# Two attention layers in one kernel: a new opening, paced stack pieces, scores 16 steps ahead, and maxima moved inside SBUF

## The edit

AHEAD goes from 14 to 16. The four 32x32 blocks of the split maxima are transposed into 32 rows of 128, and one transfer of ScalarE's queue writes them from there into q_tile, at step 1 of the group before; the scratch tensor in DRAM is gone, and the extra rows of q_tile lie elsewhere (the order of the stack's parts is new with it). SyncE issues the pieces of a stack at set steps. In the opening the tiles are zeroed by VectorE (one half of k_tile) and ScalarE (the other three halves), VectorE masks the first queries from PSUM, and the units of passes 1 and 2 come between the first scores. The edge rows have new places, and the sums of a group are taken at step 1 instead of 2. Left out of the diff are the part of SyncE's loop for layer 1, which is paced in the same manner, and moves by a step or two of some GpSimd work.

```diff
-AHEAD = 14
+AHEAD = 16
...
-    UNITS0 = {0: (("V", 0, 2),), 4: (("V", 1, 2),), 6: (("Q", 0, 3),), 8: (("Q", 1, 3),),
+    UNITS0 = {2: (("V", 0, 2),), 4: (("V", 1, 2),), 6: (("Q", 0, 3),), 8: (("Q", 1, 3),),
...
+                    tile, edges = (q_tile, q_edges) if i == 6 else (k_tile, k_edges)
+                    if m < B:
+                        dst, src, rows = tile[31:P:32, par, hs], edges[0][m], 4
+                    else:
+                        dst, src, rows = tile[15:P:16, par, hs], edges[1][m - B], 8
+                    sp.dma_start(dst.bitcast(F32), src.unsqueeze(1).broadcast_to([rows, 4, T])).then_inc(stack_loaded[half, par], 16)
+
+            def stack_half(m, half, first=0, last=8):
+                for i in range(first, last):
+                    stack_part(m, half, i)
...
-            load_x(1)
...
+            load_x(1)
+            sp.wait_ge(edges_set, 2)
+            sp.wait_ge(mrow_step, 4)
+            sp.dma_start(q_edges[0], q_edge_sb[0]).then_inc(edges_stored, 16)
+            sp.dma_start(k_edges[0], k_edge_sb[0]).then_inc(edges_stored, 16)
             sp.wait_ge(tiles_set, 2)
-            stack_half(0, 0)
+            stack_half(0, 0, 0, 6)
+            sp.wait_ge(edges_stored, 32)
+            stack_half(0, 0, 6, 8)
             load_mask(1)
             stack_half(0, 1)
             load_x(2)
+            sp.wait_ge(edges_set, 5)
+            sp.wait_ge(mrow_step, 8)
+            for r in range(2):
+                sp.dma_start(q_edges[1][:, 4 * r:4 * r + 4], q_edge_sb[1]).then_inc(edges_stored, 16)
+                sp.dma_start(k_edges[1][:, 4 * r:4 * r + 4], k_edge_sb[1]).then_inc(edges_stored, 16)
+            sp.dma_start(w_o[:, :], wo0_t.rearrange("(c p) o -> p c o", p=P)).then_inc(wo_loaded, 16)
+            load_mask(2)
+            sp.wait_ge(tiles_odd_set, 2)
             stack_half(1, 0)
...
+                if m < B:
+                    stack = (m + 1, 1) if g == 0 else (m + 2, 0)
+                    step_reached(0)
+                    if stack[0] <= B or g == 0:
+                        stack_half(*stack, 0, 2)
+                    if g == 0 and m >= 2:
+                        store_x1(m - 2)
+                    step_reached(2)
                     if gg >= 1:
                         spread_sums(gg - 1)
-                        store_inv(gg - 1)
-                        load_inv(gg - 1)
-                    if m < B and g == 1:
+                    if stack[0] <= B or g == 0:
+                        stack_half(*stack, 2, 3)
+                        step_reached(3)
+                        stack_half(*stack, 3, 4)
+                    if g == 0:
+                        if m < B - 2:
+                            load_x(m + 4)
+                        elif m == B - 1:
+                            load_x(B + 2)
+                    step_reached(4)
+                    if stack[0] <= B or g == 0:
+                        stack_half(*stack, 4, 5)
+                    if g == 0 and m >= 1:
+                        load_resid(m - 1)
+                    if g == 1:
                         if m < B - 3:
                             load_mask(m + 4)
                         elif m == B - 2:
                             load_mask(B + 1)
-                    if m >= B:
-                        if g == 0 and m + 2 < M:
+                    step_reached(5)
+                    if stack[0] <= B or g == 0:
+                        stack_half(*stack, 5, 8)
...
+            pool.memset(zero[:, :], 0.0).then_inc(zero_set, 1)
+            pool.memset(q_edge_sb[0][:, 1:4:2], 0.0).then_inc(edges_set, 1)
+            pool.memset(k_edge_sb[0][:, 1:4:2], -1.0).then_inc(edges_set, 1)
             split_x(0)
...
-            def store_max(gg):
-                act.wait_ge(max_t_done, gg + 1)
-                act.dma_start(max_rows[gg], max_t[:, :]).then_inc(max_stored, 16)
...
             def load_max(gg):
                 m, g = batch_of(gg)
                 par = m % 2
-                act.wait_ge(max_stored, 16 * (gg + 1))
-                if m < B:
-                    dst = q_tile[123:P:4, par, 4 * g:4 * g + 4].bitcast(F32)
-                    act.dma_start(dst.rearrange("a s (q b c) -> a (s q) b c", b=4, c=32),
-                                  max_rows[gg].rearrange("(b hl jq) c -> hl jq b c", b=4, hl=2)).then_inc(max_loaded, 16)
-                else:
-                    src = max_rows[gg].rearrange("(b ab hl pq) c -> ab hl pq b c", b=4, hl=2, ab=2)
-                    for ab in range(2):
-                        dst = q_tile[64 * ab + 59:64 * ab + 64:4, par, 2 * g:2 * g + 2].bitcast(F32)
-                        act.dma_start(dst.rearrange("a s (q b c) -> a (s q) b c", b=4, c=32), src[ab]).then_inc(max_loaded, 16)
+                act.wait_ge(max_t_done, gg + 1)
+                if gg > 0:
+                    act.wait_ge(t_full, 8 * gg - 7)
+                dst = q_tile[63:P:64, par, 4 * g:4 * g + 4] if m < B else q_tile[31:P:32, par, 2 * g:2 * g + 2]
+                act.dma_start(dst.bitcast(F32), max_t[:, gg % 2]).then_inc(max_loaded, 16)
...
+            act.wait_ge(zero_set, 1)
+            for tile, par, done in ((q_tile, 0, tiles_set), (k_tile, 1, tiles_odd_set)):
+                act.activation(tile[:, par].rearrange("p s t -> p (s t)"), zero[:, :].broadcast_to([P, SLOTS * T]), ACT.Copy).then_inc(done, 1)
+            for half in range(2):
+                high_q0(half, 0)
+                read_unit("Q", half, 0)
+            for half in range(2):
+                read_unit("V", half, 0)
+            act.activation(q_tile[:, 1].rearrange("p s t -> p (s t)"), zero[:, :].broadcast_to([P, SLOTS * T]), ACT.Copy).then_inc(tiles_odd_set, 1)
+            for half in range(2):
+                read_unit("Q", half, 1)
+            for half in range(2):
+                high_q0(half, 1)
+            for half in range(2):
+                read_unit("V", half, 1)
             load_max(0)
...
                     exponent(t)
-                    if s % 8 == 6 and gg + 1 < 6 * B:
+                    if s % 8 == 1 and gg + 1 < 6 * B:
                         load_max(gg + 1)
...
+            def mask_q0(half):
+                dve.wait_ge(mask_loaded, 16)
+                dve.wait_ge(proj_full["Q"], half + 1)
+                dve.tensor_tensor(raw_k[:, half], misc[:, :], mask_b[:, :], ALU.mult).then_inc(masked, 1)
...
-                dve.transpose(max_t[:, :], max_split[:, :]).then_inc(max_t_done, 1)
+                if gg > 1:
+                    dve.wait_ge(max_loaded, 16 * (gg - 1))
+                for b in range(4):
+                    done = dve.transpose(max_t[:, gg % 2, 32 * b:32 * b + 32], max_split[32 * b:32 * b + 32, :])
+                done.then_inc(max_t_done, 1)
...
-            dve.memset(k_tile[:].bitcast(F32), 0.0).then_inc(tiles_set, 1)
+            dve.memset(k_tile[:, 0].bitcast(F32), 0.0).then_inc(tiles_set, 1)
...
+            mask_rows(0)
+            mask_q0(0)
+            split_w(1, "q1")
+            mask_q0(1)
+            split_w(2, "k1")
+            split_w(3, "v1")
+            mask_rows(1)
...
+            for half in range(2):
+                unit("Q", half, 0, 0, 1)
+            for half in range(2):
+                unit("V", half, 0, 0, 1)
+            start_units = {2: ("Q", 0, 1), 4: ("Q", 1, 1), 5: ("V", 0, 1), 7: ("V", 1, 1), 11: ("Q", 0, 2), 13: ("Q", 1, 2)}
             for t in range(AHEAD):
                 scores(t)
+                if t in start_units:
+                    unit(*start_units[t], 0, 1)
...
-                    if s % 8 == 2 and 0 < gg <= 2 * B:
+                    if s % 8 == 1 and 0 < gg <= 2 * B:
```

More of the change, by code:

```diff
@@ L66, in build, with stack_parts @@
         for half in range(2):
-            stack_total[half, m % 2] += 16 * (8 if m < B else 10)
+            stack_total[half, m % 2] += 16 * 8
             stack_need[m, half] = stack_total[half, m % 2]
+    def stack_parts(m):
+        if m < B:
+            return (("q", "Q", 0, "hi"), ("q", "Q", 2, "hi"), ("k", "Q", 0, "hi"), ("k", "Q", 1, "hi"),
+                    ("q", "Q", 1, "lo"), ("k", "Q", 2, "lo"))
+        return (("q", "Q", 0, "hi"), ("q", "Q", 1, "lo"), ("q", "Q", 2, "hi"), ("k", "K", 0, "hi"),
+                ("k", "K", 1, "hi"), ("k", "K", 2, "lo"))
     def part_buffer(kind, m):
@@ L241, in load_mask, with stack_part @@
                 sp.dma_start(mask_b[:, :], mask[m % B].unsqueeze(0).broadcast_to([P, T])).then_inc(mask_loaded, 16)
-            def stack_half(m, half):
+            def stack_part(m, half, i):
                 par = m % 2
-                loaded = stack_loaded[half, par]
                 hs = slice(4 * half, 4 * half + 4)
-                if m >= 2:
+                if i == 0 and m >= 2:
                     sp.wait_ge(t_full, step0(m - 2) + 4 * groups(m - 2) * (half + 1))
-                for tile, kind, order in ((q_tile, "Q", ("hi", "lo", "hi")), (k_tile, "Q" if m < B else "K", ("hi", "hi", "lo"))):
+                if i < 6:
```

(118 more changed lines are left out.)

97 lines of the change are left out of this document (34 added, 63 removed).

## The program it belongs to

```python
# layer 0: 8 heads of 32, queries = keys = values
q = heads(x.T @ Wq.T)
logits = (scale * q @ q.T * cmask + (1 - cmask) * NEG) * rmask
x = x + (softmax(logits) @ q @ Wo.T).T
# layer 1: 16 heads of 16
att = Q @ K.T / 4 + b
x = x + softmax(att * m + (1 - m) * NEG) @ V
```

## Baseline

| | before |
|---|---|
| time, median of 3 runs | 1560.88 us (1560.4 to 1565.4) |
| the profiled execution, time and span | 1566.32 us, span 1564.5 us |
| TensorE busy | 1397.0 us, 89% |
| VectorE busy | 1137.0 us, 73% |
| ScalarE busy | 956.5 us, 61% |
| GpSimd busy | 751.5 us, 48% |
| row maximum of one step, VectorE (L639) | 1217 ns, 768 of them |
| exponential of one step, ScalarE (L554) | 1026 ns, 768 of them |
| granted TensorE clock, mean | 0.976 |
| bytes moved by DMA | 199.03 MB, mean 127 GB/s |

### One profiled run, no edit

One profiled execution on the slowest core, in us unless ns is written; L12 is line 12 of the kernel. 1 busy time (PEld: TensorE's weight loads), 2 busy tenths in 40 slices (PEclk: granted clock), 3 DMA queues, 4 the chain that ended last, 5 costly groups with the idle time before them and its releaser, 6 DMA issues.

```text
span 1564.5 us, 22690 instructions
## 1 busy us (share of the span) xinstructions
PE 1397.0 (89%) x7872; PEld 609.8 (39%) x7872; DVE 1137.0 (73%) x1265; ACT 956.5 (61%) x1089; POOL 751.5 (48%) x524
## 2 busy tenths in 40 slices
PE   3799999999999999989989989988999899899874
PEld 2454444444444445433333333333333333333321
DVE  5687767777777777768777777767887777777781
ACT  2265556555555554546667667666776667677664
POOL 7555555555666564524344434534443543445212
PEclk9999999999999999989999999999999999999898
DMA  6334445555554544343443344344334433433402
GB/s 188 126 115 147 148 148 159 156 156 161 163 151 150 148 147 122 114 131 94 130 118 108 115 132 129 96 125 132 109 116 145 130 103 123 127 96 101 138 25 70
DMA packets 157298, 199.03 MB, mean 127 GB/s; under 512 B 62496, under 2 KB 63904, under 8 KB 157120
## 3 DMA queue, kind: packets, MB, share of 16 engines
q1 hardware_dynamic: 130752, 194.43, 40.6%
q10 hardware_dynamic: 26432, 3.15, 1.4%
HBM read 76.42 MB, written 19.66 MB: 61 GB/s over the span
## 4 chain that ended last, share of the span: by engine, by line
PE 56%; DMA 15%; DVE 9%; ACT 7%; issue 5%; SPq 4%; POOL 1%; ACTq 0%; POOLq 0%; DVEq 0%
PE ctx_bank L809 16%; PE pair L793 16%; PE misc L753 11%; PE pair L776 10%; DMA q_tile<-max_rows 8%; ACT probs L554 6%; DVE row_max L639 4%; DMA resid<-in_x 4%; DVE acc_y L659 4%; SPq L256 2%; PE misc L820 1%; DMA inv_rows<-inv_flat 1%; PE misc L822 1%; ACT v L524 1%; DMA inv_sum<-inv_rows 1%
## 5 line engine op out<-in xcount | busy, mean ns | idle before, releaser
L639 DVE TENSOR_REDUCE row_max<-pair 128x2 f32<-128x1024 f32 x768 | 928.0, 1217 | 272.6 <-PE pair L776 269.1
L554 ACT ACTIVATE probs<-pair 128x1024 f32<-128x1024 f32 x768 | 783.2, 1026 | 540.2 <-PE pair L793 513.5
L793 PE MATMUL pair<-q_tile,k_tile 64*128 64x512 f32 (+1 forms) x1536 | 444.3, 480 | 53.1 <-DMA q_tile<-max_rows 34.8
L776 PE MATMUL pair<-k_tile,q_tile 64*128 64x512 f32 (+1 forms) x1536 | 380.5, 414 | 52.6 <-ACT probs L554 47.4
L809 PE MATMUL ctx_bank<-probs,v 128*32 128x512 f32 x3072 | 416.1, 614 | 4.9 <-ACT ctx_sb L563 3.1
L793 PEld LDWEIGHTS pair<-q_tile,k_tile 64*128 64x128 f32 (+1 forms) x1536 | 179.0, 188 | 492.3 <-issue 293.8
L442 POOL TENSOR_TENSOR ctx_sb<-ctx_sb,inv_sum 128x512 f32<-128x512 f32 x64 | 81.9, 1280 | 422.0 <-DMA inv_sum<-inv_rows 414.7
L776 PEld LDWEIGHTS pair<-k_tile,q_tile 64*128 64x128 f32 (+1 forms) x1536 | 195.4, 191 | 117.4 <-ACT probs L554 80.7
L431 POOL TENSOR_TENSOR acc_y<-probs 128x1024 f32<-128x1024 f32 x64 | 151.2, 2385 | 13.1 <-ACT probs L554 11.4
L440 POOL TENSOR_TENSOR context<-ctx_sb,inv_sum 128x512 f32<-128x512 f32 x32 | 41.1, 1285 | 215.8 <-issue 107.3
L809 PEld LDWEIGHTS ctx_bank<-probs,v 128*32 128x32 f32 x3072 | 61.4, 108 | 138.6 <-issue 131.9
(11 more groups left out here) (64 smaller groups left out, 1036.7 us busy)
## 6 DMA issues: line engine op xcount, KB each, us to landing
q_tile<-hi_q SPq DMA_DIRECT2D x96, 256.0 KB
k_tile<-hi_k SPq DMA_DIRECT2D x96, 256.0 KB
inv_sum<-inv_rows SPq DMA_DIRECT2D x96, 256.0 KB
q_tile<-lo_q SPq DMA_DIRECT2D x48, 256.0 KB
k_tile<-lo_k SPq DMA_DIRECT2D x48, 256.0 KB
x_tile<-in_x SPq DMA_DIRECT2D x16, 512.0 KB, 5.4
mask_b<-in_mask SPq DMA_DIRECT2D x32, 256.0 KB, 5.9
k_tile<-hi_q SPq DMA_DIRECT2D x32, 256.0 KB
```

Source lines behind the costliest of these rows:

```text
L554: act.activation(probs[:, t % RING], pair[t_tenancy(t) % 3][:, :], ACT.Exp, scale=SCALE[layer(m)]).then_inc(exp_done, 1)
L639: dve.tensor_reduce(dst, pair[s_tenancy(t) % 3][:, :], AX.X, ALU.max).then_inc(reduce_done, 1)
L776: done = pe.matmul(bank[:, j], q_tile[rows, par, slot, c * P:(c + 1) * P], k_tile[rows, par, slot], start=True, stop=True)
L793: done = pe.matmul(bank[:, j], k_tile[rows, par, slot, c * P:(c + 1) * P], q_tile[rows, par, slot], start=True, stop=True)
```

## Forecast, written ahead of the run

TensorE was taken to bound the kernel from the first transposed scores on. 1560.9 - 30 (maxima) - 17 (opening) + 1 (two more steps ahead) + 4 (transposes, tighter stacks) = 1519 us, range 1500 to 1542.

## Timing with the edit

The edit saved 4.0% of the run time.

The kernel after takes 1499.62 us (median of 4 runs, 1497.07 to 1501.02); the kernel before took 1562.1 us (4 runs, 1560.4 to 1565.4). The ratio is 0.9596, 95% interval 0.9572 to 0.9619: 62.5 us less. The prediction said 1519 (1500 to 1542), 42 us less: right in direction, too small by a third.

A forecast was written before the change was run, and what follows sets the result against it.

The forecast's parts named there:

- The opening: Before the first transposed scores: scores begin near 25 us, not 50.34, first transposed scores near 49, not 66.87; gain 17 us.
- The wait for the maxima: TensorE's waits for the maxima's trip through DRAM, mostly after 600 us, vanish; 30 of 34.8 us counted as gain.
- What layer 1 gave back: Steps without projections also wait for ScalarE, 47.4 us in all, and take back some of the 34.8 us.
- three more small transposes a group, with tighter stacks: Three more small VectorE transposes in each group, plus tighter stacks in layer 0, cost 4 us together.
- Layer 0: TensorE bounds it, idling only for scattered reasons; no gain of its own, tighter stacks there share a 4 us cost.
- Sixteen steps ahead: Two more steps ahead lengthen opening and tail by about 1.2 and 1.1 us each, shorten the middle; about +1 us.
- The way to slower that the prediction named: Layer 0 stack parts land 1 us late in 32 groups, layer 1 gains nothing: near 1581 us; slower had chance 0.05.
- the tail: At the kernel's end, two more steps ahead lengthen it by about 1.1 us each.

## Afterwards

### Why the prediction was right in direction and too small

Below, layer 0, layer 1, the opening and the tail are stretches between the starts of the same exponentials (8, 256 and 752 of 768) in both traces.

**The main cause of the 62.5 us** (1562.1 to 1499.6) is not one but three, read from two traces that are 69.2 us apart; the largest is the earlier transfer of the maxima. The faster opening gives 20.0 us: exponential 8 starts at 63.5 and not 83.5 us. This is seen in the traces alone; no run put the old opening back. Layer 0 gives 17.9 us: VectorE no longer waits for the load of the residual, which leaves a group earlier. This move alone, in the kernel before, shortened layer 0 by 20.7 us. Layer 1 gives 27.2 us, mostly because the transfer of the maxima leaves at step 1 of the group before and not at step 6: with it put back to step 6 the kernel took 1522.9 us, 20 to 23 us more. The path inside SBUF as such seems to be worth little: with the late transfer on the new path layer 1 took 847.9 us, in the kernel before, on the old one, 851.8. These two kernels differ in other things as well, and an early transfer through DRAM was not tried.

**The opening: right.** The prediction put the first scores at 25 us, the first transposed ones at 49 and the gain at 17. They came at 20.98 and 43.4, and the gain was 20.0.

**The wait for the maxima: the mechanism right, its price mis-sized in two ways that nearly cancel.** The prediction counted 30 us of the 34.8 us that TensorE waited for them. All 34.8 went, and layer 1 got 27.2 us shorter, so that the term came out near is in part luck. It left out what can come behind a stop: at half clock the same work takes longer. TensorE's timeline in the kernel before shows one such stop:

```profile
1021.05 0.50 PE L793 MATMUL pair<-q_tile,k_tile 64*128 64x512 f32 x2
...
1025.11 0.79 PE L793 MATMUL pair<-q_tile,k_tile 64*128 64x512 f32 x2 [2.33 <-DMA q_tile<-max_rows]
...
1027.84 0.79 PE L793 MATMUL pair<-q_tile,k_tile 64*128 64x512 f32 x2
```

and the windows view of the same stretch the clock (window, us, busy us and count of PE, PEld, DVE, ACT and POOL, granted clock, DMA share, GB/s):

```profile
1015.00:1020.00 5.00, 4.97 (x36) 2.00 (x34) 3.97 (x4) 3.12 (x4) 0.53 (x1) 1.00 1.01 262
1020.00:1025.00 5.00, 2.78 (x20) 1.23 (x18) 1.64 (x3) 2.56 (x3) 2.03 (x2) 1.00 0.23 76
1025.00:1030.00 5.00, 4.89 (x22) 2.56 (x22) 3.04 (x3) 2.05 (x2) 0.00 (x0) 0.51 0.37 88
1030.00:1035.00 5.00, 5.00 (x34) 2.10 (x28) 3.34 (x6) 3.06 (x4) 2.60 (x3) 0.81 0.95 311
```

After 2.33 us without the maxima the granted clock is 0.51, the lower of its two levels (1.2 and not 2.4 GHz), and the same pair of matmuls takes 0.79 us instead of 0.50. In the kernel before, all seven falls of the clock between 700 and 1480 us stand beside such a wait, of 0.9 to 3.0 us. In layer 1 the same 4690 matmuls kept TensorE busy for 767.2 us before and 751.3 after: 15.9 us, more than the 11.3 us that its idle time fell (84.6 to 73.3). The Trainium skill, "TensorE: Matmul & The Clock Gate", section "HAM oscillation — how this bites in real kernels", describes waits for a DMA after which the array starts each stretch at the lower clock; the trace agrees, with the clock of 0.51 behind such a wait, though not each wait of this kind was followed by a fall (the one of 1.96 us that ended at 1094.5 us was not).

Not every fall is the transfer's either. With the late transfer put back into the kernel after, the clock fell six times in layer 1, but only two of these falls stand beside a wait for the maxima. And with the residual's load alone moved back, where no maxima come late, it still fell near 970, 1131, 1223 and 1397 us, and TensorE was busy for 757.4 us in layer 1. That is 6.1 us more than in the kernel after, so this much of the 15.9 us can come and go without the transfer; how much of the rest is the transfer's was not isolated.

**What layer 1 gave back was mis-sized too.** The prediction expected ScalarE to take some of the gain back; TensorE's wait for it fell, from 47.4 to 40.4 us. With the maxima there in time, TensorE waits for VectorE's row maxima instead: 22.5 us in layer 1 against 4.5 before, and 8.3 us for the low part of x, against none. The prediction had priced three more small transposes a group, with tighter stacks, at 4 us. Each 32x32 transpose takes 200 ns, as long as the one of 128x32 before it (211 ns), so a group has 0.6 us more of VectorE. The two instructions that split a group's maxima take longer as well, by 0.4 us a group (28.7 us in layer 1 before, 52.0 after). So VectorE is busy for 706.6 of 824.6 us in layer 1 (86%) where it was for 651.1 of 851.8 (76%). That these instructions are what TensorE waits for was not tested by itself.

**Layer 0: the step that failed.** The prediction read layer 0 as bounded by TensorE with scattered waits, had no gain there and charged it a part of the 4 us for tighter stacks. It gained 17.9 us. Diff and trace together had the hint: the residual's load moves from the second group of a pass to the first, and VectorE waited 38.2 us for it, 14 times, before it could add the residual x to the projected output. The row maxima and the second addition stand behind that one in VectorE's queue and come late with it, and TensorE needs both. The prediction names only waits of TensorE; there it shows, from 100 to 620 us, as 6.2 us for the residual addition and 11.2 us for row maxima. The load alone, moved in the kernel before, took the kernel from 1565.0 to 1547.5 us (ratio 0.9859, 0.9797 to 0.9921) and layer 0 from 591.1 to 570.4. The reverse shows much less: moved back alone in the kernel after, it brought 16.3 us of VectorE's waits back, layer 0 took 4.8 us longer, and the kernel's time (1503.1 us, ratio 0.9569) can't be told from that of the kernel after. There the load took 4.3 us from issue to landing and not 6.4, so VectorE waited 1.2 us each time and not 2.7; another part of the change, not isolated, has this share. The other parts that could have made the gain alone did not: the new order of sums and V units changed nothing (1561.7 us, ratio 1.0003), and leaving out the pacing of the transfers in the kernel after cost nothing clear of noise (1502.8 us, ratio 0.9604).

**Sixteen steps ahead: mis-sized.** The prediction charged it 1 us. Alone in the kernel before it cost 7.5 us (1571.8 us, ratio 1.0048, 1.0021 to 1.0075). What it costs in the kernel after was not measured.

**The way to slower that the prediction named** (stack pieces landing after step 8 in layer 0) did not happen in the kernel after, but it is close by: with only the order of sums and V units put back, the last piece came late 14 times, 28.8 us of waits, and the kernel took 1560.7 us. So the new order gains nothing by itself, but the new place of the sums in the transfer queue needs it.

**The range** ended at 1500, 0.4 us above the measured time. The missing term of layer 0, 17.9 us, is as large as the miss of 19.4 us (1519 to 1499.6), but the other terms were not exact either: against the traces the opening was 3 us too small, the tail gained 4.1 us where a cost stood, and for the maxima stood 30 us where layer 1 gained 27.2.

### What to carry to other kernels

List every transfer whose place in its queue a diff moves, and read the waits of all engines for it, not only of the one that bounds the kernel: a wait on an in-order engine reaches the bounding one under other names. Price a stop of TensorE as its own length plus, where the granted clock falls behind it, the slower matmuls; compare busy time of the same count of matmuls, and look in a second run without the stop for how often the clock falls anyway. When a wait is taken away, look for the engine that is next: its small instructions have a price per instruction. And test a cause in both kernels: what makes the whole gain in the one may be worth little in the other.

### What the runs showed of the hardware that was not expected

A VectorE transpose of 32x32 takes 200 ns and one of 128x32 takes 211 ns, as the views of the tile show (before, then after: durations min/median/max in ns, first and last start):

```profile
L653 DVE STREAM_TRANSPOSE max_t<-max_split x96: 211/211/215, 62.0 to 1529.7; 128x32 f32<-128x32 f32 x96
```

```profile
L732 DVE STREAM_TRANSPOSE max_t<-max_split x384: 199/200/205, 35.7 to 1462.2; 32x32 f32<-32x32 f32 x192
```

In the kernel before, no wait of TensorE for the maxima was longer than 3.0 us, yet the granted clock fell beside seven of them, to 0.51 over the 5 us behind the one shown above. It fell behind shorter waits too: with the residual's load moved back in the kernel after, TensorE waited 0.66, 0.69 and 0.40 us for ScalarE and VectorE from 965 to 970 us, and the window from 970 to 975 us has a granted clock of 0.66. In that stretch eight products took 1.89 us, and 1.07 us at the full clock 5 us later.
